# Score matmuls on all 64 rows of a row group, and probability-times-value groups issued one at a time

## What was changed

Both kinds of score matmul read all 64 rows of their row group. The rows behind the data are cleared once in the query operand, and hold ones in the key operand. The three rows of the maxima, which the row-maximum scores now read as well, are cleared by a small transfer with each load of operands; the maxima overwrite them later, as before. The groups of probabilities times values are issued one per unit: in layer 0 in units 3 and 5, and 0 and 1 of the next half; in layer 1 in units 3, 5 and 7, and 1 of the next half.

```diff
-M_ROWS = PAIR_ROWS + TERMS
-LOAD_DMAS = 6
+LOAD_DMAS = 8
...
+        zero_rows = sb("zero_rows", [TERMS, HG * S], BF16)
...
                 else:
+                    hold(sp, zeros_ready, 1)
                     hold(sp, consts_ready, CONST_STEPS)
...
+                    sp.dma_start(qk_ops[to:to + TERMS, r, 0].rearrange("s h t -> s (h t)"), zero_rows[:]).then_inc(ops_in[r], 16)
...
-                at, end = grp * ROWS_G, grp * ROWS_G + PAIR_ROWS
+                at, end = grp * ROWS_G, (grp + 1) * ROWS_G
...
-                at, end = grp * ROWS_G, grp * ROWS_G + M_ROWS
+                at, end = grp * ROWS_G, (grp + 1) * ROWS_G
...
-                    if is_job(late[0]) and u == 1:
-                        for g in (2, 3):
-                            probs_v(i, par, n, late[0] - n, late[1], g)
+                    if is_job(late[0]) and u in (0, 1):
+                        d = late[0] - n
+                        if u == 1:
+                            probs_v(i, par, n, d, late[1], 3)
+                        elif layer_of(late[0]) == 0:
+                            probs_v(i, par, n, d, late[1], 2)
                     if is_job(n) and u < UNITS[layer_of(n)]:
-                        if u == 5:
-                            for g in (0, 1):
-                                probs_v(i, par, n, 0, hf, g)
+                        early = {3: 0, 5: 1} if layer_of(n) == 0 else {3: 0, 5: 1, 7: 2}
+                        if u in early:
+                            probs_v(i, par, n, 0, hf, early[u])
...
+            for r in range(4):
+                nc.vector.memset(q_ops[:, r].rearrange("p h s -> p (h s)").bitcast(U32), 0)
             nc.vector.memset(v_aug[:], 0.0).then_inc(zeros_ready, 1)
...
+            made(nc.gpsimd.memset(zero_rows[:].bitcast(U32), 0))
```

More of the change, by code:

```diff
@@ L333, in seq_postln_kernel @@
         N_CONSTS = 6 + 2 + 2 + 3 + 2 + 2
-        CONST_STEPS = 22
+        CONST_STEPS = 23
         IDENT_STEPS = 3
```

## The computation

```python
x = _layernorm(x + attn_ref(x, Wq, Wk, Wv, Wo, bo))          # layer 0: causal, S=256
h = x + (attn(ln1(x)) @ wo + bo)                              # layer 1: not causal
hn2 = _layernorm(h, ln2_g, ln2_b).reshape(-1, 128)
idx = argmax(hn2 @ gate_w + gate_b)                           # one of 8 experts
y = relu(hn2 @ w1[e] + b1[e]) @ w2[e] + b2[e]                 # of the chosen expert
x = _layernorm(h + y[idx])
# attn: softmax(q k^T / sqrt(8)) v for each head, in float32
```

## Where the time went without the edit

| | |
|---|---|
| time, median of 3 runs | 748.74 us (745.63 to 757.27) |
| profiled execution: time, span | 748.21 us, 746.4 us |
| TensorE matmuls busy | 618.2 us (83%) |
| TensorE mean granted clock | 0.87 |
| VectorE busy | 489.8 us (66%) |
| ScalarE busy | 413.8 us (55%) |
| GpSimd busy | 436.6 us (58%) |
| TensorE share of the chain that ended last | 65% |

### Its profile

The page is one execution under the profiler, slowest core; times in us unless marked ns, Lnnn a source line. Parts: engine busy times, 40 slices in busy tenths (PEclk is TensorE's granted clock), DMA queues, the critical chain, the costliest instruction groups (busy, mean ns, idle before and its releaser), DMA issues.

```text
span 746.4 us, 21238 instructions
## 1 busy us (share of the span) xinstructions
PE 618.2 (83%) x6008; PEld 351.3 (47%) x6009; DVE 489.8 (66%) x1428; ACT 413.8 (55%) x974; POOL 436.6 (58%) x926
## 2 busy tenths in 40 slices
PE   3688999999999998888888887888888885299993
PEld 1345555555555554433333333334334333299892
DVE  1457666666667667777778668777767854368773
ACT  2056554555556555556666556666656663077772
POOL 5056555555555568643667666766656555357774
PEclk9999877798779889879989779889878997599997
DMA  4355642223323333333233322332322310433320
GB/s 117 104 150 159 175 129 88 80 92 101 89 76 94 90 88 88 87 88 87 81 94 96 88 79 93 93 93 81 98 55 63 97 58 15 136 84 91 91 72 14
DMA packets 85243, 68.13 MB, mean 91 GB/s; under 512 B 13220, under 2 KB 70199, under 8 KB 85184
## 3 DMA queue, kind: packets, MB, share of 16 engines
q1 hardware_dynamic: 76272, 55.77, 26.4%
q0 software_dynamic: 2960, 6.91, 2.6%
q10 hardware_dynamic: 5952, 4.73, 2.2%
HBM read 44.34 MB, written 22.69 MB: 90 GB/s over the span
## 4 chain that ended last, share of the span: by engine, by line
PE 65%; DVE 9%; issue 8%; POOL 5%; ACT 5%; DMA 3%; SPq 2%; DVEq 1%; ACTq 0%; POOLq 0%
PE ps_acc L564 14%; PE ps_max L495 14%; PE ps_max L502 5%; DVE negmax L968 5%; PE ps_x L615 5%; PE ps_mv L588 4%; PE ps_max L763 4%; PE ps_acc L639 3%; PE ps_acc L625 3%; PE ps_acc L775 3%; PE ps_acc L632 2%; PE ps_exp L763 2%; PE ps_mv L775 1%; PE ps_x L607 1%; PE ps_exp L533 1%
## 5 line engine op out<-in xcount | busy, mean ns | idle before, releaser
L968 DVE TENSOR_REDUCE negmax<-ps_max 128x2 f32<-128x512 f32 (+1 forms) x448 | 302.4, 682 | 172.8 <-PE ps_max L502 94.7
L801 ACT ACTIVATE probs<-ps_exp 128x512 f32<-128x512 f32 x448 | 259.9, 595 | 139.2 <-PE ps_exp L533 134.6
L495 PE MATMUL ps_max<-qk_ops 48*128 48x256 bf16 (+1 forms) x1024 | 181.4, 285 | 70.4 <-DVE negmax L968 41.0
L533 PE MATMUL ps_exp<-qk_ops 51*128 51x256 bf16 (+1 forms) x1024 | 185.6, 282 | 1.4 <-ACT probs L801 1.3
L564 PE MATMUL ps_acc<-probs,v_aug 128*32 128x256 f32 (+1 forms) x2048 | 145.1, 407 | 1.4 <-POOL probs L1320 1.0
L1320 POOL TENSOR_SCALAR_AFFINE_SELECT probs<-probs 128x256 f32<-128x256 f32 (+1 forms) x192 | 91.2, 486 | 89.7 <-ACT probs L801 88.9
L495 PEld LDWEIGHTS ps_max<-qk_ops 48*128 48x128 bf16 x1024 | 66.1, 99 | 164.1 <-DVE negmax L968 65.6
L564 PEld LDWEIGHTS ps_acc<-probs,v_aug 128*32 128x32 f32 x2048 | 56.6, 119 | 59.0 <-issue 35.3
L502 PE MATMUL ps_max<-causal_g,shifted_b 64*128 64x256 bf16 (+2 forms) x384 | 81.2, 308 | 0.0
L533 PEld LDWEIGHTS ps_exp<-qk_ops 51*128 51x128 bf16 x1024 | 64.1, 99 | 6.1 <-ACT probs L801 2.9
L1333 POOL CAST m_parts<-negmax 128x16 bf16<-128x16 f32 x64 | 12.7, 198 | 72.6 <-DVE negmax L968 70.0
(11 more groups left out here) (143 smaller groups left out, 998.4 us busy)
## 6 DMA issues: line engine op xcount, KB each, us to landing
parts_dram<-parts SPq DMA_DIRECT2D x32, 384.0 KB, 3.0
qk_ops<-parts_dram SPq DMA_DIRECT2D x128, 96.0 KB
qk_ops<-parts_dram SPq DMA_DIRECT2D x128, 64.0 KB
trow<-rows_dram SPq DMA_DIRECT2D x39, 130.0 KB, 2.1
qk_ops<-parts_dram SPq DMA_DIRECT2D x128, 32.0 KB
xin<-in_L_attn_x_dram SPq DMA_DIRECT2D x16, 128.0 KB, 2.1
qk_ops<-m_rows SPq DMA_DIRECT2D x128, 6.0 KB
xres<-in_L_attn_x_dram SPq DMA_DIRECT2D x16, 128.0 KB, 2.4
```

The lines of the kernel that those rows point to most:

```text
L495: last = nc.tensor.matmul(bank[:, a * nk:(a + 1) * nk], q_ops[at:end, r, h, blk * P:(blk + 1) * P], k_ops[at:end, r, h, 0:nk], start=(a == ...
L533: last = nc.tensor.matmul(bank[:, w * nq:(w + 1) * nq], k_ops[at:end, r, h, kb * P:(kb + 1) * P], q_ops[at:end, r, h, q0:S], start=(w == 0 ...
L801: nc.scalar.activation(probs[:, hf, u], ps_exp[u % 2][:], ACT.Exp, scale=SCALE).then_inc(exp_done, 1)
L968: nc.vector.tensor_reduce(dst, src, AX.X, ALU.max, negate=True).then_inc(max_reduced, 1)
```

## Forecast, written ahead of the run

The prediction took TensorE to set the pace, part of the time at the lower of its two clock levels. From 748.7 us it took 20 (clock) and 9 (layer 1) and added 1 (transfers): about 720 us, range 685 to 750.

## Timing with the edit

The kernel now needs 2.7% more time.

The changed kernel is slower: 769.94 us, median of 4 runs (765.09 to 773.95), against 748.49 us; the ratio is 1.027, with a 95% interval of 1.021 to 1.032. Executions of one and the same kernel spread by some 3% (over all its runs the kernel before took 736.67 to 765.23 us), so a single trace shows where time goes, not the size of a small difference.

What follows compares the result with a forecast made beforehand.

Steps and rivals of the forecast that it cites:

- brings the clock back sooner in about a third of the low stretches: TensorE in the attention jobs: fuller score matmuls and dealt-out groups shorten half-speed time by 32 us, net 20 us.
- score matmuls on 64 rows help the clock: Score matmuls: 64 rows for 48 or 51 put more of the array to work; no size of its own.
- moving a group into a wait behind unit 7: Layer 1: a group moves to unit 7, ahead of TensorE waits of 0.96 and 0.89 us; 9 us gained, at most 17.
- charged 1 us: 128 more transfers of 6 KB and some clearing at the start cost 1 us, as loads run ahead of their use.
- The way to the other side: Strongest contrary case: the clock does not respond and layer 0 waits for GpSimd's mask; about 760 us, no chance of its own.
- a clock that doesn't respond: First half of the contrary case: TensorE's granted clock gains nothing from the change; no size of its own.
- waits for GpSimd's mask: Layer 0, unit 0: the group now issued there waits for the mask of the unit before, some 0.5 us in 32 halves.

## Review

### Why the prediction was wrong

The prediction was about 720 us, in a range of 685 to 750; the kernel took 769.94.

**The main cause.** In layer 0 the groups of probabilities times values, issued one per unit, leave TensorE at 1.2 GHz for longer. The kernel before had ten stretches at 0.50 there, of 6 to 10 us; the changed kernel had six, but four of them lasted 23 to 37 us. Nearly the same number of matmuls in layer 0 needs 284 us of TensorE's time after, 251 before, at a mean granted clock of 0.80 in place of 0.86. With the groups of layer 0 alone paired again, and all else of the change kept, the kernel took 739.70 us, and layer 0 went from 313 to 278 us at a clock of 0.93. With the single groups alone (of both layers), put into the kernel before, it took 844.49 us, and layer 0 ran at a mean clock of 0.58.

**The step that failed.** The prediction said that fuller tiles and a group dealt into a half in which the clock was low together do what it called "brings the clock back sooner in about a third of the low stretches", for 20 us net. For the dealing out, the sign was wrong. The low stretches became fewer and much longer, and layer 0 grew by 36 us. Before, each of the ten rises came during or within some 2 us behind a close run of float32 matmuls on all 128 rows of the array, two groups (1.93 us) and the projection of the attention's output (1.22 us). Dealt out, one group (1.08 us) and the projection stand there: behind them the clock rose in two of five places in the changed kernel, and in one of 13 in the kernel with single groups alone, where it stayed at 0.50 through 50 us in which TensorE was busy for 50.00. The Trainium skill ("TensorE: Matmul & The Clock Gate", Part 1: The HAM clock gate) says that the clock is gated by how busy the engine has been, and that activity releases the throttle. Read as time without a gap, that rule would have let the clock rise in those stretches; the trace differs, and it decides: busy time alone did not bring the clock back here, and what the busy time consisted of and how it lay together made the difference.

**What was right about the rows.** The prediction held that score matmuls on 64 rows help the clock. The runs bear that out. With transfers of zeros and paired groups in both, 48 and 51 rows took 772.66 us (760.01 to 777.73) and 64 rows 745.06 us (737.49 to 752.48), at mean clocks of 0.852 to 0.888 and 0.900 to 0.933. In the one trace of each the gain lies in layer 1 alone (a clock of 0.94 against 0.85). The columns are the same, so rows that only multiply zeros were worth some 22 us (between the fastest runs) to 27 us (between the medians). The transfers that these rows need cost about as much, so that without the single groups nothing was left: 745.06 us, a ratio to the kernel before of 1.000 (0.992 to 1.008). The single groups cost less beside rows and transfers, 769.94 us, than without them, 844.49; which of the two softens them was not separated.

**Layer 1.** The prediction counted 9 us there for moving a group into a wait behind unit 7. Layer 1 took 297 us after and 307 before, and TensorE's idle time fell by 9 us; the wait for ScalarE at a change of job went from 0.96 to 0.48 us in the place looked at. The size held, in part by luck: with 64 rows and pairs in both layers, layer 1 took 295 us as well, without the moved group, through a clock of 0.94.

**The transfers.** They were charged 1 us, since the loads run ahead of their use. The loads do, but the transfer that brings the row maxima to the operands shares their queue, and it does not. This term of the sum was sized too small. Each transfer of zeros holds the queue for 0.7 us, TensorE's wait for the maxima rose from 1.1 to 16.1 us, and the transfers alone, with 48 and 51 rows and pairs, took the kernel to 772.66 us, where the kernel before took 750.83 on the same chip; TensorE waited 26.6 us for the maxima there.

**The way to the other side.** Named were a clock that doesn't respond and waits for GpSimd's mask of some 0.5 us in each of 32 halves. Those waits came to 5.2 us in 13 places, and the clock did respond, downward. That the 760 us named for it came near was luck: the main cause was not in them.

**What stays open.** Splitting the pair of unit 5 alone cost some 5% (787.48 us); splitting the late one, of unit 1, alone is not clear of the spread (760.36 us, beside 753.97), though with it split the clock stayed low behind the pair of unit 5 and the projection three times, for 19 us; both cost 12.5%. So that close run is not enough by itself. No run moved a pair as a whole away from the projection, so whether the pair or its place counts is not shown. How the clock weighs the mix was not measured, only where it rose and where it didn't.

### What to carry to other kernels

Where TensorE's clock swings between its two levels, look in the timeline for what stands just ahead of each rise, and don't break it up: spreading dense matmuls evenly among thin ones can lose more than the waits that it fills. Change the two parts of such an idea one at a time; here fuller tiles gained, dealing out lost, the transfers that the tiles needed lost too, and the sum hid all three. Before adding a small transfer to a queue, look for the one transfer behind it that somebody waits for.

### What the runs showed that I had not expected

- TensorE stayed at 1.2 GHz through 50 us with a busy time of 50.00 us, in score matmuls of 48 and 51 rows with single groups between them.
- Widening the score matmuls from 48 and 51 to 64 rows, with rows that add nothing to the sums, took the kernel from 772.66 to 745.06 us, at mean clocks of 0.852 to 0.888 and 0.900 to 0.933.
- Splitting the late pair (not clear of the spread) and the early one (some 5%) cost 12.5% together; layer 0 took 297 and 320 us with one of them, 373 with both, 277 with neither.
